# Memory layer of a five-layer model: the feature map of the queries on ScalarE and GpSimd, that of the keys on VectorE

## The edit

For the queries (even n) ACT makes relu(-x) into `ebuf` and relu(x) straight into the feature tile `skq`, and the bank's counter `relued` rises after both. Then it makes the exp as before, and POOL adds the exp to `skq` behind the rotation of the same projection (`query_features`), counted in `q_summed`. DVE no longer makes the feature map of the queries. The keys are made as before. PE may write the queries' bank again after DVE's shuffle (`rot_ready`). The wait for `q_ready` stands ahead of ACT's first relu of a unit's queries, and DVE takes that projection in one part ahead of `out_weighed(u, 1)`. For the first queries of a unit the addition on POOL comes at the head of the next unit's work.

```diff
         def project(u, n):
-            pe.wait_ge(elu_ready, max(ONE, cnt(u, 8, n - 1)))
+            if n % 2:
+                pe.wait_ge(elu_ready, cnt(u, 4, n // 2))
+            else:
+                pe.wait_ge(rot_ready, max(ONE, cnt(u, 8, n - 1)))
...
         def densities(u):
             pe.wait_ge(z_placed, cnt(u, 4, 4))
-            pe.wait_ge(elu_ready, cnt(u, 8, 8))
+            pe.wait_ge(elu_ready, cnt(u, 4, 4))
+            pe.wait_ge(q_summed, cnt(u, 4, 4))
...
         def exponent(u, n):
             act.wait_ge(projected, cnt(u, 8, n + 1))
-            act.activation(ebuf[:, n % 2, :, :], s.bank(PR + n % 2).rearrange("p (c t) -> p c t", c=2), ACT.Relu,
-                           scale=-1.0).then_inc(relued, 1)
+            if n % 2:
+                act.activation(ebuf[:, 1, :, :], pair, ACT.Relu, scale=-1.0).then_inc(relued, 1)
+            else:
+                act.wait_ge(q_summed, cnt(u, 4, n // 2))
+                if n == 0 and u > 1:
+                    act.wait_ge(q_ready, cnt(u - 1, 2, 0))
+                act.activation(ebuf[:, 0, :, :], pair, ACT.Relu, scale=-1.0)
+                act.activation(skq[:, u % 2, QUERY, n:n + 2, :], pair, ACT.Relu).then_inc(relued, 1)
...
+        def query_features(u, n):
+            pool.wait_ge(exped, cnt(u, 8, n + 1))
+            queries = skq[:, u % 2, QUERY, n:n + 2, :]
+            pool.tensor_tensor(queries, queries, ebuf[:, 0, :, :], ALU.add).then_inc(q_summed, 1)
...
         for u in range(UNITS - 1):
+            query_features(u + 1, 0)
             shift(u, 1)
             rope(u + 1, 0)
             weigh(u, 0)
             rope(u + 1, 1)
             weigh(u, 1)
-            for n in range(2, 6):
-                rope(u + 1, n)
+            rotated(u + 1, 2, 6)
             shift(u + 1, 0)
-            rope(u + 1, 6)
-            rope(u + 1, 7)
+            rotated(u + 1, 6, 8)
...
         def take_projection(u, n):
             dve.wait_ge(relued, cnt(u, 8, n + 1))
...
-            dve.wait_ge(exped, cnt(u, 8, n + 1))
-            dve.scalar_tensor_tensor(skq[:, u % 2, KEY if n % 2 else QUERY, 2 * p:2 * p + 2, :], pair, 0.0, ebuf[:, n % 2, :, :],
-                                     ALU.max, ALU.add).then_inc(elu_ready, 1)
+            if n % 2:
+                if n == 1 and u > 1:
+                    dve.wait_ge(q_ready, cnt(u - 1, 2, 0))
+                dve.wait_ge(exped, cnt(u, 8, n + 1))
+                dve.scalar_tensor_tensor(skq[:, u % 2, KEY, 2 * p:2 * p + 2, :], pair, 0.0, ebuf[:, 1, :, :],
+                                         ALU.max, ALU.add).then_inc(elu_ready, 1)
...
             if u + 2 < UNITS:
-                take_projection(u + 2, 0, (0,))
+                take_projection(u + 2, 0)
             out_weighed(u, 1)
-            if u + 2 < UNITS:
-                take_projection(u + 2, 0, (1,))
             density_math(u + 1)
```

More of the change, by code:

```diff
@@ L1175, in infini_layer @@
     projected, relued, exped, elu_ready = sem("projected"), sem("relued"), sem("exped"), sem("elu_ready")
+    q_summed = sem("q_summed")
     cos_ready, rot_ready, sin_ready, roped = sem("cos_ready"), sem("rot_ready"), sem("sin_ready"), sem("roped")
@@ L1564, in exponent @@
         def exponent(u, n):
+            pair = s.bank(PR + n % 2).rearrange("p (c t) -> p c t", c=2)
             act.wait_ge(projected, cnt(u, 8, n + 1))
-            act.activation(ebuf[:, n % 2, :, :], s.bank(PR + n % 2).rearrange("p (c t) -> p c t", c=2), ACT.Relu,
-                           scale=-1.0).then_inc(relued, 1)
+            if n % 2:
[6 more added lines that the diff above has]
+                act.activation(skq[:, u % 2, QUERY, n:n + 2, :], pair, ACT.Relu).then_inc(relued, 1)
             act.wait_ge(relued, cnt(u, 8, n + 1))
@@ L1707, in _, with rotated @@
         pool.wait_ge(consts, ONE + 4)
-        for n in range(6):
-            rope(0, n)
+        def rotated(u, first, last):
+            for n in range(first, last):
+                rope(u, n)
+                if n % 2 == 0:
+                    query_features(u, n)
+        rotated(0, 0, 6)
         shift(0, 0)
-        rope(0, 6)
-        rope(0, 7)
+        rotated(0, 6, 8)
         for u in range(UNITS - 1):
+            query_features(u + 1, 0)
             shift(u, 1)
@@ L1751, in _, with take_projection @@
         every = lambda q: q.unsqueeze(1).to_broadcast([P, US, 4])
-        def take_projection(u, n, parts=(0, 1)):
+        def take_projection(u, n):
             pair = s.bank(PR + n % 2).rearrange("p (c t) -> p c t", c=2)
@@ L1757, in take_projection @@
             both = lambda a: a.rearrange("p c (s t) -> p (c s) t", s=2)
[L1758 to L1768, removed]
-            dve.wait_ge(exped, cnt(u, 8, n + 1))
-            dve.scalar_tensor_tensor(skq[:, u % 2, KEY if n % 2 else QUERY, 2 * p:2 * p + 2, :], pair, 0.0, ebuf[:, n % 2, :, :],
-                                     ALU.max, ALU.add).then_inc(elu_ready, 1)
+            dve.wait_ge(relued, cnt(u, 8, n + 1))
+            if n == 0 and u:
+                dve.wait_ge(scored, cnt(u, 2, -1))
+            dve.wait_ge(roped, max(ONE, cnt(u, 8, n - 1)))
+            dve.tensor_tensor(both(ktmp[:, p % 2, :, :] if n % 2 else tq[:, p, :, :]), both(pair), cos, ALU.mult).then_inc(cos_ready, 1)
+            dve.stream_shuffle(rot[:, n % 2, :, :].rearrange("p c t -> p (c t)"), s.bank(PR + n % 2), SWAP).then_inc(rot_ready, 1)
+            if n % 2:
[4 more added lines that the diff above has]
+                                         ALU.max, ALU.add).then_inc(elu_ready, 1)
         def sum_keys(u, p):
@@ L1779, in sum_keys @@
                     dve.memset(zin[:, :, 0], 1e-6).then_inc(z_carried, 1)
-            dve.wait_ge(elu_ready, cnt(u, 8, 2 * p + 2))
+            dve.wait_ge(elu_ready, cnt(u, 4, p + 1))
             dve.tensor_reduce(zin[:, 4 * p:4 * p + 4, 1:5],
```

## The computation

```python
def elu1(x): return jax.nn.elu(x) + 1.0
q, k, v = jnp.split(xn @ w_qkv, 3, axis=-1)
qr, kr = rope(q, pos), rope(k, pos)
def step(carry, inp):                      # one segment of 32 tokens
    mem, z = carry
    sdpa = softmax(mask(qr_s @ kr_s.T * SCALE)) @ v_s
    sq, sk = elu1(q_s), elu1(k_s)
    out = beta * (sq @ mem) / (sq @ z + 1e-6) + (1 - beta) * sdpa
    prev_v = (sk @ mem) / (sk @ z)
    mem = mem + sk.T @ (v_s - prev_v)
    z = z + sk.sum(axis=2)
    return (mem, z), out
```

## Baseline

| | PE | DVE | ACT | POOL |
|---|---|---|---|---|
| busy us in the whole execution | 1698.4 | 1494.3 | 1013.2 | 878.7 |
| share of the span | 83% | 73% | 50% | 43% |

### Profiler output for the unedited kernel

One profiled execution on the slowest core, in us unless ns is written; L12 is line 12 of the kernel. 1 busy time (PEld: TensorE's weight loads), 2 busy tenths in 40 slices (PEclk: granted clock), 3 DMA queues, 4 the chain that ended last, 5 costly groups with the idle time before them and its releaser, 6 DMA issues. The chain is left out here.

```text
span 2037.7 us, 63138 instructions
## 1 busy us (share of the span) xinstructions
PE 1698.4 (83%) x26252; PEld 1008.9 (50%) x26252; DVE 1494.3 (73%) x2794; ACT 1013.2 (50%) x1745; POOL 878.7 (43%) x875
## 2 busy tenths in 40 slices
PE   6999999997389579898898889888873895898976
PEld 2222222222278246776677667767652782333432
DVE  4888888882756388888888878888727562678874
ACT  3787877775111354545454444445431123656653
POOL 2455444530635175656566555566505351112110
PEclk8899999999599779999999999999996896999988
DMA  6930000002122100000000000000021221000000
GB/s 253 417 133 1 2 1 1 2 1 94 42 60 65 47 7 19 19 20 10 21 21 15 19 19 19 9 19 19 19 100 39 61 66 47 1 0 11 5 11 16
DMA packets 55429, 88.19 MB, mean 43 GB/s; under 512 B 10112, under 2 KB 42240, under 8 KB 54784
## 3 DMA queue, kind: packets, MB, share of 16 engines
q1 hardware_dynamic: 50048, 73.90, 10.4%
q0 software_dynamic: 5120, 10.53, 1.6%
HBM read 27.47 MB, written 46.43 MB: 36 GB/s over the span
## 5 line engine op out<-in xcount | busy, mean ns | idle before, releaser
L1095 DVE TENSOR_REDUCE work<-psum 128x1 f32<-128x512 f32 x512 | 325.7, 685 | 67.1 <-PE psum L933 54.6
L1026 ACT ACTIVATE work<-psum 128x512 f32<-128x512 f32 x512 | 277.8, 597 | 91.1 <-PE psum L944 78.9
L933 PE MATMUL psum<-work 32*128 32x512 bf16 x1024 | 197.5, 396 | 13.1 <-POOL work L875 6.0
L944 PE MATMUL psum<-work 32*128 32x512 bf16 x1024 | 199.6, 384 | 9.4 <-ACT work L1026 9.4
L1678 POOL TENSOR_TENSOR work<-work,w 128x512 f32<-128x512 f32 x128 | 139.5, 1090 | 126.7 <-DVE work L1764 125.1
L1688 POOL TENSOR_TENSOR work<-work 64x512 f32<-64x512 f32 x128 | 162.4, 1269 | 24.7 <-PE psum L1351 16.9
L1329 PE MATMUL psum<-xn,w 128*128 128x256 f32 x512 | 145.4, 409 | 30.3 <-DVE work L1770 20.7
L1566 ACT ACTIVATE work<-psum 128x512 f32<-128x512 f32 x128 | 76.4, 597 | 177.5 <-PE psum L1329 176.6
L2183 POOL DMA_INDIRECT moe_out<-work x96 | 98.2, 1023 | 117.8 <-DVE work L2398 98.0
L956 PE MATMUL psum<-work 128*32 128x512 f32 x1024 | 137.2, 608 | 4.9 <-ACT work L1026 4.9
L933 PEld LDWEIGHTS psum<-work 32*128 32x128 bf16 x1024 | 45.0, 92 | 191.7 <-DVE work L1095 115.1
(11 more groups left out here) (332 smaller groups left out, 3867.6 us busy)
## 6 DMA issues: line engine op xcount, KB each, us to landing
moe_in<-sq SPq DMA_DIRECT2D x64, 512.0 KB, 6.4
sq<-work SPq DMA_DIRECT2D x320, 32.0 KB
work<-expert_w SPq DMA_DIRECT2D x2, 4624.0 KB, 14.7
work<-moe_in SPq DMA_DIRECT2D x52, 129.0 KB, 2.2
rs<-moe_out SPq DMA_DIRECT2D x16, 256.0 KB, 4.3
w<-weights SPq DMA_DIRECT2D x1, 3440.0 KB, 14.1
x<-x_in SPq DMA_DIRECT2D x4, 512.0 KB, 6.3
out<-x SPq DMA_DIRECT2D x8, 256.0 KB, 2.0
```

Of the source, the lines that this page charges most:

```text
L933: mm = pe.matmul(bank_of("max", n), qop[rows(r), Q % QBUF, part, qt * P:(qt + 1) * P], kop[rows(r), Q // KV % 2, part, :], start=part == 0 ...
L944: mm = pe.matmul(bank_of("exp", n), kop[rows(r), Q // KV % 2, part, kt * P:(kt + 1) * P], qop[rows(r), Q % QBUF, part, :], start=part == 0 ...
L1026: act.activation(E[:, kt % 2, r, :], bank_of("exp", n), ACT.Exp).then_inc(exped, 1)
L1095: dve.tensor_reduce(mx[:, Q % 2, qt, r:r + 1], bank_of("max", n), AX.X, ALU.max).then_inc(maxed, 1)
```

## A guess before measuring

The prediction took PE and DVE together to set the memory layer's pace, each waiting for the other in turn. From 2049 us it took 23 us off for PE's shorter waits and added 4 us at the unit's end: 2030 us, range 2012 to 2047.

## On the chip

Run time went up by 1.6%.

| | median us | runs | range |
|---|---|---|---|
| before | 2049.89 | 4 | 2044.7 to 2053.01 |
| after | 2082.64 | 4 | 2079.6 to 2087.8 |

The changed kernel is slower: the ratio to the kernel before is 1.0165, with a 95% interval from 1.0135 to 1.0195, or some 33 us. The forecast was 2030 us with a range up to 2047 us.

The account below looks back on a forecast made before the run.

Parts of the forecast that it names:

- The mix of work: Memory layer: ACT and POOL have room; over about 15 units POOL goes from 30 to some 36 us in 50, ACT to some 27.
- The gain of 23 us: PE's waits for banks and differences' transfers, 31 us or 2 us a unit; three quarters counted as saved, 23 us.
- The banks' part: PE stood 15.1 us for banks until DVE's feature map; part of the 31 us of which three quarters should go.
- The transfers' part: PE stood 16.3 us for the differences' transfers, starting after a `chain` right behind a query's feature map; part of the 31 us.
- The end of the unit: First queries wait on ACT for the last inner product; `out_weighed` begins 1.3 us later, counted as 4 us over 15 units.
- The forecast of a loss, 2055 us: `out_weighed` and memory update slip 1.3 us each unit, POOL's additions delay rotated keys; 20 us and more lost; slower: chance 0.10.

## Looking back

### Why the prediction was wrong

**The main cause of the loss is a new wait in the middle of each unit.** The exponentials of all query projections share one buffer, whose last reader is now POOL's addition, queued behind POOL's rotation. ACT stood 53.5 us until this addition ended, part of it before its own projection was done. Behind that projection in ACT's program order stand the copies of the differences, and behind them PE's update of the memory: PE waited 20.0 us for ACT there, where it had not waited for ACT at all. A second buffer for the exponentials took the kernel from a ratio of 1.0165 to 1.0045 and this wait to 2.3 us. Putting the copies ahead of that projection on ACT, with the single buffer left, took it to 1.0055 and the wait to nothing.

**The mix of work: right, but it decided nothing.** The prediction said that ACT and POOL had room for what they were given. They had: in the layer ACT is 50% and POOL 67% busy after the change (302.6 and 402.4 us in 600). A free share of an engine says nothing of when its next instruction ends, and the loss came from two instructions that ended late. The addition took 1.28 us and not the 1.53 us that had been assumed, which changed nothing in the outcome.

**The gain of 23 us: wrong, and it would have failed without the new wait too.** It took three quarters of 31 us of PE's waiting, half for banks and half for the transfers of the differences, because both came behind a pass of DVE that the change removes. The banks' part was sound: PE's wait for them fell from 16.9 to 9.3 us. The transfers' part was not. A run that removed DVE's pass over the queries from the kernel before, and put nothing in its place, left that wait at 18.4 us (16.3 before) and the time at a ratio of 0.9992 (0.9974 to 1.0009). So the term of 23 us measures as about 2 us, not told from nothing. The differences need PE's inner product of the same step, so DVE only reached that wait earlier: in the unit looked at they were ready 0.17 us sooner and not 0.67 us. Nor would more have helped: SyncE issues the 16 transfers of that step one behind the other, over some 11 to 13 us. It was still busy with the eight of the first differences when the second ones had been ready for 1.9 to 3.5 us, in each of the 12 units that have such a step. The prediction saw PE stand for these transfers and took DVE as what they came behind; they came behind one another. The little that PE gained at the banks did not shorten the loop from recall over differences and transfers to the update. That this loop sets the pace of the unit is argued from these waits; no run shortened it.

**The end of the unit: named, and rightly held to be small.** The prediction saw that the first queries now wait on ACT for the last inner product, so that `out_weighed`, DVE's product behind the two passes of those queries, begins later. It priced this at 4 us, and gave the full delay of 20 us as the way to a loss. The delay came: `out_weighed` began 2.5 to 2.8 us behind that product in all 15 units, against 0.04 to 2.0 us before, and ACT stood 133.6 us there. But with those queries made as before the kernel still had a ratio of 1.0146 (1.0127 to 1.0165), against 1.0165. With two buffers already there the same edit gave 1.0031 for 1.0045, with intervals that overlap. So the longest wait of ACT cost little or nothing, and the shorter one, 53.5 us, cost 1.2 points.

**The step that failed most: a wait put at nothing.** The sum of 2049 - 23 + 4 has no term for the middle of the unit; the wait there cost 1.2 points, some 25 us. The forecast of a loss, 2055 us, spoke of the end of the unit and of POOL's additions delaying the rotated keys, and so had the wrong place. It had not followed the buffer of the exponentials to its new last reader, though the diff shows the line `act.wait_ge(q_summed, cnt(u, 4, n // 2))`.

**What stays open.** Of the ratio of 1.0045 with two buffers, all goes when POOL's additions are left out (1.0001). Part can be DVE's small copies, which took 700 ns each beside the additions and 416 ns without them; but PE stood only 3.4 us for them with two buffers and 2.0 us without the additions, from 750 us on. The runs do not tell this from the additions' time on POOL itself.

### What to carry to other kernels

When work moves to engines with room, write down for every buffer who its last reader becomes, and what stands behind the wait for that reader in the program order of the engine that refills it. If a copy for the critical loop stands there, give the buffer a second copy or turn the order round. And before counting an engine's saved passes as a gain, ask what that engine would wait for next: one run with the pass left out altogether gives about the most that moving it can bring. When the critical engine waits for transfers, look also at when the queue that issues them is free, not only at when their data is ready.

### What the runs showed of the hardware

A small DVE copy (64 x 32, SBUF to SBUF) has a median of 178 ns in the kernel before and 1038 ns after the change, and single ones took up to 1.30 us in both. The time goes with POOL's additions of the rotated keys, 64 x 512 with both inputs in SBUF. In the changed kernel:

```profile
1094.51 2.58 POOL L1700 TENSOR_TENSOR work<-work 64x512 f32<-64x512 f32 x2
1094.65 2.89 DVE L1811 COPY work<-work 64x32 f32<-64x32 f32 x4
```

The four copies, which start just behind POOL's first one, end at 1097.54, shortly after POOL's second one at 1097.09. With the queries' additions left out, POOL's pair runs from 1026.38 to 1028.96 and the copies begin only at 1027.86, beside its second half:

```profile
1026.38 2.58 POOL L1700 TENSOR_TENSOR work<-work 64x512 f32<-64x512 f32 x2
...
1027.86 1.76 DVE L1811 COPY work<-work 64x32 f32<-64x32 f32 x4
```

They take 1.76 us together. The copies seem to stand until the POOL instruction that they meet has ended, and the change moved them to meet two in place of one. The Trainium skill says the same in "SBUF — State Buffer", section "Who interferes with whom": VectorE and GpSimd have one pair of ports in common, copies can be of the kind that takes it, and whoever starts first holds it for the whole instruction. The trace agrees with that, at 2.89 us for four copies against 1.76 us.

The differences (128 x 512, both inputs in SBUF) show the same. They took 694 ns before the change, 823 ns after it and 820 ns with the queries' additions left out. After the change 24 of 60 met no POOL instruction and took 692 ns; the 36 that met one took 910 ns on the mean, up to 1.12 us where they started behind POOL's product for the rotation (L1690):

```profile
1069.94 1.09 POOL L1690 TENSOR_TENSOR work<-work,w 128x512 f32<-128x512 f32 x1 [2.69 <-DVE work L1783]
...
1070.45 1.12 DVE L1868 TENSOR_TENSOR work<-work 128x512 f32<-128x512 f32 x1
```

In the kernel before, 30 of them met POOL's addition of the rotation (L1683), but began 0.04 to 0.06 us ahead of it. There DVE kept its 0.69 us, and POOL took 1.77 to 1.81 us, where it took 1.26 to 1.29 otherwise:

```profile
1017.39 0.69 DVE L1850 TENSOR_TENSOR work<-work 128x512 f32<-128x512 f32 x1
1017.43 1.80 POOL L1683 TENSOR_TENSOR work<-work 128x512 f32<-128x512 f32 x1
```

In these places the one that started second took longer. The slower differences cost no time that can be measured: with the additions left out the differences took 820 ns, and the kernel was level with the one before (ratio 1.0001).

Two relus of ACT from the same bank, 0.60 us each by their own length, begin 0.50 us apart (1074.02 and 1074.52), so the second cost 0.5 us of ACT's time, less than the 0.597 us that the prediction had counted.
